# Moving the low half of each FFN tile from GpSimd to VectorE in a fused adaLN block

## The edit

VectorE does the same subtraction right behind its own `hidden`, once ScalarE's `high` is done, and GpSimd no longer does it. Buffers, semaphores and their counts are unchanged.

```diff
             # VectorE
+            def hidden_lo(i, j):
+                dve.wait_ge(hi_done, i * J + j + 1)
+                dve.tensor_tensor(hl[:, j % 2, 1], hid[:], hl[:, j % 2, 0], ALU.subtract).then_inc(lo_done, 1)
...
                 attend_early(j, b)
                 hidden(i, j)
+                hidden_lo(i, j)
                 if j == 0 and not first(i, j):
                     finish(i - 1)
                 attend(j, b)
...
             for j in range(J):
                 hidden(last, j)
+                hidden_lo(last, j)
                 if j == 0:
                     finish(last - 1)
             # GpSimd
-            def hidden_lo(i, j):
-                pool.wait_ge(hi_done, i * J + j + 1)
-                pool.tensor_tensor(hl[:, j % 2, 1], hid[:], hl[:, j % 2, 0], ALU.subtract).then_inc(lo_done, 1)
...
-                hidden_lo(i, j)
                 attend(j, b)
...
-            for j in range(J):
-                hidden_lo(B - 1, j)
```

## The program it belongs to

```
h  = layernorm(x)*(1+ca)+sa
Q, K, V = split(layernorm(h)*gamma+beta) @ W_in + b_in;  K, V = rotary(K), rotary(V)
A  = 0.5*sum(cos_sim(K)*cos_sim(V), rows) + 0.5
x1 = x + ga*((A*Q) @ W_out + b_out + h)
h2 = layernorm(x1)*(1+cb)+sb
out = x1 + gb*(fwht(silu(h2 @ W1.T) * (h2 @ W3.T)) @ W2.T)      # 2048 hidden columns
```

## The kernel as it stood

| | before |
|---|---|
| time, median of 3 | 2949.69 us |
| profiled execution: time, span | 2948.78 us, 2947.0 us |
| TensorE busy (share of the span) | 2820.9 us (96%) |
| VectorE / ScalarE / GpSimd busy | 1625.4 / 867.8 / 546.7 us (55 / 29 / 19%) |
| TensorE busy from 490 to 600 us | 110.00 of 110.00 us |
| GpSimd subtract (L1188) | 256 times, 1240 ns each |
| waits of TensorE's matmuls and weight loads after 480 us | 3.1 us for issue, 0.6 us for the GpSimd subtract, once |

### Its profile

The page is one execution under the profiler, slowest core; times in us unless marked ns, Lnnn a source line. Parts: engine busy times, 40 slices in busy tenths (PEclk is TensorE's granted clock), DMA queues, the critical chain, the costliest instruction groups (busy, mean ns, idle before and its releaser), DMA issues.

```text
span 2947.0 us, 39675 instructions
## 1 busy us (share of the span) xinstructions
PE 2820.9 (96%) x13268; PEld 1329.1 (45%) x13268; DVE 1625.4 (55%) x4330; ACT 867.8 (29%) x1590; POOL 546.7 (19%) x566
## 2 busy tenths in 40 slices
PE   6556999999999999999999999999999999999999
PEld 2323444444444444444444444444444444444444
DVE  5887546464654636465563746466464646546411
ACT  4434232222323232232323223232322323232221
POOL 1262212111121211112121211112121111212111
PEclk9778999999999999999999999999999999999999
DMA  7201010010101010010201001020100101010000
GB/s 252 95 22 50 1 41 31 14 57 7 65 0 57 15 37 34 11 61 0 72 0 39 32 11 61 0 72 0 39 32 14 57 4 68 0 39 33 15 33 15
DMA packets 51032, 109.74 MB, mean 37 GB/s; under 512 B 5649, under 2 KB 6929, under 8 KB 48353
## 3 DMA queue, kind: packets, MB, share of 16 engines
q1 hardware_dynamic: 50912, 108.58, 10.5%
HBM read 74.88 MB, written 33.69 MB: 37 GB/s over the span
## 4 chain that ended last, share of the span: by engine, by line
PE 92%; DVE 5%; issue 2%; ACT 0%; POOL 0%; DMA 0%; SPq 0%; POOLq 0%; DVEq 0%; ACTq 0%
PE gate_ps L427 8%; PE gate_ps L428 7%; PE gate_ps L429 7%; PE lin_ps L429 7%; PE lin_ps L427 7%; PE lin_ps L428 7%; PE acc L450 7%; PE acc L452 7%; PE acc L451 7%; PE bank L427 7%; PE bank L429 7%; PE bank L428 7%; PE bank L470 1%; PE bank L474 1%; DVE w L652 1%
## 5 line engine op out<-in xcount | busy, mean ns | idle before, releaser
L1188 POOL TENSOR_TENSOR hl<-hid,hl 128x512 f16<-128x512 f32 x256 | 317.3, 1240 | 1841.5 <-ACT hl L1041 1841.5
L900 DVE SCALAR_TENSOR_TENSOR hid<-lin_ps,u,hid 128x512 f32<-128x512 f32 x256 | 192.1, 751 | 571.2 <-PE lin_ps L429 567.3
L427 PE MATMUL gate_ps<-h2t,w 128*128 128x512 f16 x1024 | 389.0, 380 | 8.3 <-DVE h2t L895 8.3
L428 PE MATMUL gate_ps<-h2t,w 128*128 128x512 f16 x1024 | 389.1, 380 | 0.0
L429 PE MATMUL gate_ps<-h2t,w 128*128 128x512 f16 x1024 | 389.0, 380 | 0.0
L450 PE MATMUL acc<-w2t,hl 128*128 128x512 f16 x1024 | 388.1, 379 | 0.1
L427 PE MATMUL lin_ps<-h2t,w 128*128 128x512 f16 x1024 | 388.1, 379 | 0.0
L428 PE MATMUL lin_ps<-h2t,w 128*128 128x512 f16 x1024 | 388.1, 379 | 0.0
L429 PE MATMUL lin_ps<-h2t,w 128*128 128x512 f16 x1024 | 388.1, 379 | 0.0
L451 PE MATMUL acc<-w2t,hl 128*128 128x512 f16 x1024 | 388.1, 379 | 0.0
L452 PE MATMUL acc<-w2t,hl 128*128 128x512 f16 x1024 | 388.1, 379 | 0.0
(11 more groups left out here) (219 smaller groups left out, 3779.5 us busy)
## 6 DMA issues: line engine op xcount, KB each, us to landing
xa<-in_L_attn_X SPq DMA_DIRECT2D x16, 1024.0 KB, 5.3
x_rows<-xa SPq DMA_DIRECT2D x64, 256.0 KB, 2.2
xb<-x_rows SPq DMA_DIRECT2D x16, 1024.0 KB, 5.7
block_out<-xb SPq DMA_DIRECT2D x64, 256.0 KB, 2.1
w2t<-in_L_ffn_W SPq DMA_DIRECT2D x8, 1024.0 KB, 5.4
w<-in_L_wmod SPq DMA_DIRECT2D x6, 1024.0 KB, 13.5
ca<-mod_rows SPq DMA_DIRECT2D x16, 256.0 KB, 5.8
sa<-mod_rows SPq DMA_DIRECT2D x16, 256.0 KB, 5.9
```

Of the source, the lines that this page charges most:

```text
L427: pe.matmul(ps, lh, rh, start=k == 0, stop=False)
L428: pe.matmul(ps, lh, rl, start=False, stop=False)
L900: dve.scalar_tensor_tensor(hid[:], lin_ps[:], u3[:, j:j + 1], hid[:], ALU.mult, ALU.mult).then_inc(hid_done, 1)
L1188: pool.tensor_tensor(hl[:, j % 2, 1], hid[:], hl[:, j % 2, 0], ALU.subtract).then_inc(lo_done, 1)
```

## On the chip

Change in run time: +2.8%.

The kernel got slower: 3031.11 us (median of 4 runs, 3029.25 to 3032.88) against 2949.74 us, a ratio of 1.0277 with a 95% interval of 1.0265 to 1.0289. That is 81.4 us more; 50 were forecast. The profiled execution has a span of 3027.5 us against 2947.0.

What follows compares the result with a forecast made beforehand. The prediction took TensorE's gapless matmuls as the bound, newly stalled by VectorE's order: 15 x (1.1 + 2.2) = 50 us, less 0.6 us, gives about 2999 us, 8 in 10 between 2984 and 3010; 0.93 slower.

Steps and rivals of the forecast that it cites:

- GpSimd's subtract was off the path, so removing it gives nothing: Steady part: TensorE's matmuls run without a gap; removing GpSimd's slow subtract gives back only about 0.6 us, in the last batch.
- In steps 4 to 14 the delay is absorbed by idle time: VectorE's some 1.4 us delay costs nothing there: it idles about 2 us or more, or its result is not yet wanted.
- Step 15: the copy of `h2t` comes late, 1.1 us per batch: Copy behind the subtract would end about 1624.2 us; its first matmul starts near 1624.4 instead of 1623.29, 15 times.
- Steps 1 to 3: three delays in a row make the transposes of z1 wait, 2.2 us per batch: Carried delays move the low half freeing z1 tile 3's bank from 1654.2 to about 1657.8 us; transposes wait, 15 times.
- 1.1 + 2.2: Forecast loss per batch in us: the `h2t` copy of step 15 plus the z1 transposes behind steps 1 to 3.
- A stall costs its own length: In the sum 15 x (1.1 + 2.2) = 50 us each TensorE stall counts its length only, with no clock term.
- `modulate` might run quicker without GpSimd beside it: Strongest way to the other side: quicker small VectorE operations, copy's delay within 0.3 us, both stalls vanish, 2949 us; 'the same' 0.05.
- the forecast stall: The wait of the z1 transposes behind steps 1 to 3, forecast at 2.2 us per batch, 15 times.

## Review

### Why the prediction was wrong in size and right in direction

The main cause of the slowdown: TensorE, which had run almost without gaps, now waits in steps 0, 2 and 3 of each batch for work that VectorE does late, because the subtract and the wait for ScalarE ahead of it (0.69 + 0.70 us) stand in VectorE's order before that work in steps 15, 1, 2 and 3. With the subtract of steps 1, 2, 3 and 15 back on GpSimd and the other twelve left on VectorE, the kernel took 2950.1 us, the time of before (ratio 1.0001), against 3031.1 with all sixteen moved.

- *GpSimd's subtract was off the path, so removing it gives nothing.* Right. TensorE waited for it once, for 0.6 us.
- *In steps 4 to 14 the delay is absorbed by idle time.* Right, by the run with the four subtracts put back: those of steps 4 to 14 were still on VectorE, which was 60% busy, and no time was lost.
- *Step 15: the copy of `h2t` comes late, 1.1 us per batch.* Right. The step from 15 to 0 takes 8.80 us instead of 7.77, so 1.03 us per batch; with this subtract alone put back the kernel took 3015.7 us, 15.4 us less, which is 15 x 1.03.
- *Steps 1 to 3: three delays in a row make the transposes of z1 wait, 2.2 us per batch.* This is the step that failed, in its size: by the starts of its matmuls TensorE lost about 3.8 us there in a batch of the loop, 0.5 us at the transposes of step 2 and 3.3 us at those of step 3. The mechanism was right, and without the loop's jump so was the number: with VectorE's loop begun at step 9 a batch took 173.36 us against 170.06 before, 3.30 us more, where 1.1 + 2.2 were forecast. But the prediction gave the subtract of step 0 no delay and no reason for that, and let `hidden` of step 1 begin as soon as lin was ready. VectorE's loop begins at that step, and its jump back leaves 2.04 us idle between its last work of step 0 and the first of step 1. Before, VectorE had finished early enough that this gap ended just as lin came: the trace put the idle 2.03 us down to TensorE. The subtract of step 0 used that slack up, `hidden` came some 1.4 us late, and the further delays went on top of it. A batch in the loop took 174.9 us, 4.85 us more than before. Moving the start of VectorE's loop from step 1 to step 9 gave back 25.6 us (3005.6 us); the same move in the kernel before gave nothing (2949.5 us).
- *A stall costs its own length.* This failed too, as a term that the sum lacked. After the stall in step 3 the granted clock fell to a mean of 0.57 over 4 us in about every second batch, and from `hidden` of step 3 to that of step 4 it then took 10.42 us instead of 8.73. Seven such batches in the trace make 12 us. With the loop begun at step 9 there were still five, which is why that run did not come down to the 2999 us of the forecast.
- *`modulate` might run quicker without GpSimd beside it.* This way out did not come: its small operations (128 x 2 values) took 0.16 to 0.17 us each before and after, and its first two large ones in step 1 together 1.41 us.

The sum, if the runs are taken as parts of it: 15.4 us from step 15, 25.6 us from the jump (with what clock it cost), and 40.4 us left for the subtracts of steps 1 to 3 with the clock that falls without the jump. By places in the traces it comes out the same: 15 x 1.03 = 15.4 us in step 0, 15 x 2.27 = 34 us of the forecast stall (2.27 is 3.30 less 1.03), 13 jumps at 1.5 us (174.9 less 173.4) = 20 us, and seven falls of the clock at 1.7 us = 12 us, together 81 us.

What stays open: why the clock fell only in every second batch though the stall is alike in all (4 us laid over the stall had 1.35 busy us in an undisturbed batch and 1.46 in a disturbed one). Nor is the price of a fall fixed: with the subtract of step 15 alone put back it cost 1.6 to 3.0 us, in seven batches. And batches in the loop take 0.5 us longer in these steps than one written out. A likely reason, argued and not tested: in the kernel with the loop begun at step 9, VectorE's sequencer ran 50 instructions of its own from `hidden` of step 1 to that of step 4 in a pass of the loop, 45 of them arithmetic on registers, and 6 in the pass written out, all of them waits, and the idle time before `hidden` of step 2 was 0.19 us in the loop and 0.04 outside it.

### What to carry to other kernels

Work moved from an idle engine to a half-busy one is paid in that engine's order, not in its busy share: follow each later item of that order to the moment when the busiest engine wants it, and add up delays that come in a row with no idle time between them. An idle stretch at the start of a loop body need not be slack, even if the trace puts it all down to another engine: a jump can be hidden under that wait, and an iteration written out beside the loop, or the rows of the branch in the trace, show it. And where the busiest engine is TensorE, a new stall may be paid again in clock right behind it.

### What the runs showed of the hardware that was not expected

VectorE's jump back to the start of a long loop body (16 steps, 276 instructions with busy time) kept its sequencer from its next instruction for 2.75 to 3.04 us in each of 13 passes, and 2.04 us of that were idle time of the engine in the pass looked at. At the branch that was not taken the next instruction followed after 0.05 us. The Trainium skill, "Runtime: NRT & Kernel Launch", section "Instruction fetch mechanics", says that a taken branch whose target lies outside the pages at hand must fetch that page first. The trace agrees as far as it goes: the delay comes with the taken branches alone, and one packet on the queue that the profile calls "instruction" falls into it (between 1679.2 and 1681.4 us), but the profile does not say for which engine that packet is. "Advanced Engine Details and Errata" of the Trainium skill, section "Control Flow Timing", has about 51 ns for a branch and 108 ns for a compare-and-branch. Here the compare-and-branch instruction itself took 63 ns, and the delay behind it was some 25 times the longer of those figures; for a loop body of this length the measurement decides.

One thing did get faster and bought nothing. VectorE's multiplication of two f32 tiles in SBUF (L753) took up to 1537 ns before (about 1530 in 15 of 64) and at most 693 ns after:

```profile
L753 DVE TENSOR_TENSOR prod<-prod,ga x64: 691/692/693, 106.4 to 2791.6; 128x512 f32<-128x512 f32 x64
```

That fits the Trainium skill, "SBUF — State Buffer", section "Who interferes with whom", by which a VectorE operation with two inputs in SBUF contends with GpSimd's reads: GpSimd's subtract read SBUF at those moments (one such multiplication took 1.53 us from 1654.84, beside a subtract from 1654.35 to 1655.82), and it no longer does. VectorE was not what TensorE waited for there, so none of it reached the end.
